# Two windowed attention blocks on eight cores: attention in another order, the projected bias off the vector load, last four heads opened early

## The chip, the cores and the metric

The kernel runs on all eight cores of one Trainium2 chip. Each core takes one of the eight images and runs both layers on it, without a word to the others. The metric is the device time of the slowest core, in microseconds (us).

## The reference, cut to what matters

Both layers have the same form (the second with another epsilon). An image has 16 x 16 tokens of 192 channels, 12 heads of 16 channels. The windows are 14 x 14, so the image is padded to 28 x 28 and cut into four windows, most of whose keys are padding.

```python
shortcut = x
win = windows_14x14(pad(layer_norm(x)))            # 4 windows of 196 tokens
q, k, v = split_heads(win @ qkv_w + qkv_b)
attn = (q * scale) @ k.T + rel_h[:, :, :, :, None] + rel_w[:, :, :, None, :]
out = softmax(attn, axis=-1) @ v
x = shortcut + crop(out @ proj_w + proj_b)
x = x + gelu(layer_norm(x) @ fc1_w + fc1_b) @ fc2_w + fc2_b
```

## The kernel before, in words

A core keeps its 256 tokens in SBUF as two tiles of 128. Nothing is scheduled by a planner: each engine has a queue written out by hand, and semaphores join the queues, so the order of the calls at the end of each engine's function is the order of the work. Padded keys of a window are not multiplied out; their maxima and sums are found for 60 padded places (`pads_*`) and brought to the tokens by a product with a one-hot matrix (`scatter`).

The stages of a layer on TensorE (PE) are: transposes of the normalised tokens, products for q, k and v, products of q with the relative positions (`rel_products`), transposes for the pads, and then a wait for loads that copy q, k and the relative terms into `q_stack` and `k_stack` (`stacked`). In these stacks one product gives scores with both relative terms and the window mask in them. Products are split in a rounded high part (float32r) and a low part. Between them stand fills (`fill`), products of zeros that nothing reads.

Scores are computed twice. `by_query` makes them for a pair of heads, query by query, into bank AB or CD; VectorE (DVE) takes row maxima, in turn from both (`row_maxima`). When two pairs of a quad of four heads are through, `tops` takes the maximum with that of the pads, GpSimd (POOL) splits it in two parts (`top_parts`; quad 2 on VectorE), TensorE transposes the parts (`top_transposes`), and ScalarE (ACT) or VectorE negates them into `neg_t`. `by_key` makes the scores of one head again, key by key, and adds the negated tops by a product with `sel`; ScalarE's `exp` reads that bank. A head takes two products for the scores and two for the tops. Which bank a head uses stands in `key_banks`; a bank is free for the next head when `exp` has read it. Then follow products with v (`times_v`), denominators, reciprocals, the projection, the second normalisation and the MLP.

The bias of v goes through the projection: `v_bias_projected` multiplies it with `wp` and adds the row `proj_b` out of `vectors`, a load that spreads rows over 128 partitions. Its result lies in bank G, as do the tops of quad 0, so these wait until ScalarE has copied it. In layer 0 `wp` and `vectors` are loaded by SyncE (SP) behind the stacking loads.

In the queues below, `bank_g<-wp,columns` and `bank_g<-vectors,ident` are that bias, L921 is `by_query`, L932 `top_transposes`, L950 and L954 the two kinds of `by_key`, L696 `row_maxima`, L898 `scatter`, L813 a fill, L507 `exp`, L966 `times_v`, L610 the start of a normalisation.

Of the kernel before, what the change touches and what calls it, by code (L numbers as in the profile page):

```python
# [67 lines left out]
R_N1W, R_N1B, R_N2W, R_N2B, R_PROJ, R_FC2, VECTORS = 0, 1, 2, 3, 4, 5, 6  # L68
# [6 lines left out]
FILL_ROW, FILL_START, FILL_PADS, FILL_STACK, FILL_QUERY, FILL_NORM, FILL_SPLIT, FILL_REL = 4, 5, 4, 2, 1, 8, 1, 1  # L75


def build(nc, x, layers, const, out):
# [3 lines left out]
    with ExitStack() as ctx:  # L82
# [16 lines left out]
        sel = sb("sel", [P, QUAD], F32R)  # L99
        norm1_row, ones = sb("norm1_row", [P, 2 * D]), sb("ones", [P, P])  # L100
        rows = sb("rows", [P, TWICE * TOK])
# [36 lines left out]
        pack_max, pack_sum = sb("pack_max", [64, HEADS]), sb("pack_sum", [64, HEADS])  # L138
        pad_t = sb("pad_t", [P, 2, TILES, HEADS])
# [4 lines left out]
        neg_top = [sb(f"neg_top{g}", [P, TILES, P]) for g in range(QUADS)]  # L144
# [6 lines left out]
        hid = sb("hid", [P, MC, TOK])  # L151

# [12 lines left out]
        pad_banks, scatter_banks = (B, E), (F, H)  # L165
        pair_scores, key_banks, tops_banks, av_banks = (AB, CD), (E, F, E, F, A, E, F, A, E, F, A, E), (G, G, C), (H, G, F)
# [3 lines left out]
        pads_qb = scatter_banks[0][0:PADT, 0:HEADS]  # L170
        scattered = [bank[:, TOK:TOK + TILES * HEADS].rearrange("p (a h) -> p a h", h=HEADS) for bank in scatter_banks]
# [10 lines left out]
        s_rest = sem("stack_rest_zeroed")  # L182
        s_rows, s_row, s_zeroed, s_ones, s_spread = (sem(n) for n in ("rows_loaded", "norm1_row_loaded", "norm1_row_zeroed", "ones_set", "norm1_row_spread"))
# [32 lines left out]
        def _(sp):  # L216
# [17 lines left out]
            norm1, others = slice(R_N1W, R_N2W), slice(R_N2W, VECTORS)  # L234
# [3 lines left out]
            sp.dma_start(rows[:, :], const["rows"]).then_inc(s_rows, 16)  # L238
# [17 lines left out]
            for l in range(LAYERS):  # L256
# [16 lines left out]
                if l == 0:  # L273

                    load_wp(0)
                    load_vectors(0, others, s_vec)
# [5 lines left out]
                    load_vectors(1, others, s_vec)  # L282
# [8 lines left out]
        def _(pool):  # L291
            pool.memset(minus_half[:, :], -0.5).then_inc(s_half, 1)
# [8 lines left out]
            def make_constants():  # L301
                pool.memset(v_ones[:, :, :, HD:HD + 1], 1.0).then_inc(s_set, 1)
                pool.memset(v_ones[:, :, :, HD + 1:VW], 0.0).then_inc(s_set, 1)
                pool.memset(pack_max[:, :], NEG).then_inc(s_set, 1)
                pool.memset(pack_sum[:, :], 0.0).then_inc(s_set, 1)
                for g in range(QUADS):
                    pool.memset(neg_top[g][:, :, :], 0.0).then_inc(s_neg0, 1)
# [129 lines left out]
        def _(act):  # L437
# [100 lines left out]
            for l in range(LAYERS):  # L538
# [23 lines left out]
                for h in range(HEADS):  # L562
# [4 lines left out]
                    if h == 2:  # L567
                        pads_out(l, 1)
# [629 lines left out]
```

## Time and profile before

| | us |
|---|---|
| median of 3 runs | 115.41 (115.4 to 116.1) |
| the profiled execution | 115.89 |
| its span on the slowest core, 7 | 114.0 |
| spans of the other cores | 111.9 to 113.2 |
| PE busy in the span | 100.6 (88%) |
| DVE, ACT, POOL busy | 59.3, 40.0, 29.4 |

The time of a run is that of the slowest core. The profile is one execution, and its span runs from the first to the last instruction. Products are pipelined and their ends are modelled, so the distance between the starts of two of them tells more than the duration of one. The clock that TensorE was granted has two levels, 2.4 GHz (shown as 1.00) and 1.2 GHz (0.50).

### The profile page before, as it was taken

Reading aid. Unit: us, or ns where it says so; the run is one execution under the profiler, and the core shown is the slowest. Engines: PE = TensorE matmul, PEld = TensorE weight load, DVE = VectorE, ACT = ScalarE, POOL = GpSimd, SP = SyncE. Lnnn points to the kernel's source line nnn. Section 1 sums busy time; section 2 is a strip of 40 time slices with the busy share of each in tenths; the row PEclk is TensorE's granted clock in tenths of the full one; section 3 lists DMA queues with packets and bytes.
Section 4 is the critical chain, followed back from the end, with each engine's and each line's share of the span. In section 5 each row is a group of like instructions: output and inputs, shape, how many; then the busy total and the mean of one; then the engine's idle time right before and its main releaser. Section 6 shows DMA issues by size and latency. Waiting matters only on the chain.

```text
span 114.0 us, 1996 instructions; the slowest of 8 cores (111.9 to 114.0 us)
## 1 busy us (share of the span) xinstructions
PE 100.6 (88%) x745; PEld 80.1 (70%) x745; DVE 59.3 (52%) x156; ACT 40.0 (35%) x93; POOL 29.4 (26%) x61
## 2 busy tenths in 40 slices
PE   6689998840999999998999799988979999989990
PEld 1338994340989976875997389944969787949990
DVE  2466524580067575657974745256895515684001
ACT  1543324200014874602544442142117863303611
POOL 7599622400045000006940110225140000020000
PEclk9999999999558999999999999999999999999999
DMA  2847797848997850000000006952000000000002
GB/s 67 178 160 218 169 298 203 237 144 274 250 261 207 323 176 0 0 0 0 0 6 0 3 0 182 270 139 70 0 0 0 6 0 0 3 0 0 6 0 69
DMA packets 7336, 11.17 MB, mean 98 GB/s; under 512 B 997, under 2 KB 4198, under 8 KB 7326
## 3 DMA queue, kind: packets, MB, share of 16 engines
q1 hardware_dynamic: 6392, 9.80, 29.8%
q10 hardware_dynamic: 934, 1.24, 4.1%
q8 instruction: 6, 0.10, 0.4%
q14 instruction: 4, 0.03, 0.1%
HBM read 6.26 MB, written 0.20 MB: 57 GB/s over the span
## 4 chain that ended last, share of the span: by engine, by line
PE 33%; issue 32%; DMA 12%; DVE 8%; POOL 8%; ACT 2%; SPq 1%; POOLq 1%; DVEq 0%
PE bank_cd L873 7%; DMA vectors<-in_vectors 7%; PE bank_g L807 5%; PE bank_cd L1032 3%; PE bank_ab L807 3%; DVE row_max L696 3%; DMA q_stack<-rel_hi 3%; POOL w_hi L337 2%; PE bank_h L813 2%; DMA norm_row<-in_vectors 2%; PE bank_ab L921 2%; POOL rel_heads L313 2%; PE bank_e L807 2%; PE bank_h L807 2%; PE bank_cd L1041 1%
## 5 line engine op out<-in xcount | busy, mean ns | idle before, releaser
L813 PE MATMUL bank_h<-blank 128*128 128x512 bf16 x55 | 16.9, 429 | 1.6 <-DVE blank L748 1.0
L299 POOL TENSOR_TENSOR norm_rstd<-norm_var,minus_half 128x2 f32<-128x2 f32 x4 | 2.8, 699 | 35.4 <-DVE norm_var L616 35.4
L696 DVE TENSOR_REDUCE row_max<-bank_ab 128x4 f32<-128x1024 f32 x6 | 7.3, 1224 | 8.4 <-PE bank_ab L921 8.4
L813 PEld LDWEIGHTS bank_h<-blank 128*128 128x128 bf16 x55 | 5.6, 106 | 8.2 <-issue 3.7
L873 PEld LDWEIGHTS bank_cd<-q_full,rel_heads 96*84 96x84 f32 x112 | 9.8, 156 | 0.4
L873 PE MATMUL bank_cd<-q_full,rel_heads 96*84 96x32 f32 (+1 forms) x112 | 9.7, 242 | 0.0
L1032 PE MATMUL bank_cd<-w,hid 128*128 128x192 f32 x48 | 8.8, 326 | 0.0
L696 DVE TENSOR_REDUCE row_max<-bank_cd 128x4 f32<-128x1024 f32 x6 | 7.3, 1218 | 2.6 <-PE bank_cd L921 2.6
L1032 PEld LDWEIGHTS bank_cd<-w,hid 128*128 128x128 f32 x48 | 7.7, 190 | 0.0
L448 ACT ACTIVATE xn_hi<-bank_ab 128x256 fp32r<-128x256 f32 x8 | 2.8, 384 | 13.6 <-PE bank_ab L821 13.6
L807 PE MATMUL bank_g<-wp,columns 128*128 128x192 f32 x12 | 3.5, 446 | 4.5 <-DMA vectors<-in_vectors 4.5
L507 ACT ACTIVATE probs<-bank_e 128x480 f32<-128x480 f32 x10 | 5.7, 571 | 4.7 <-PE bank_e L954 4.7
L661 DVE TENSOR_TENSOR rel_lo<-bank_cd,rel_hi 84x512 fp32r<-84x512 f32 x4 | 2.7, 686 | 8.6 <-ACT rel_hi L471 8.6
L807 PEld LDWEIGHTS bank_g<-wp,columns 128*128 128x128 f32 x12 | 2.7, 258 | 4.6 <-issue 4.5
L471 ACT ACTIVATE rel_hi<-bank_cd 84x512 fp32r<-84x512 f32 x4 | 2.4, 594 | 9.8 <-PE bank_cd L873 9.8
L921 PE MATMUL bank_ab<-k_stack,q_stack 128*128 128x256 f32 x24 | 5.5, 358 | 0.0
L950 PE MATMUL bank_e<-q_stack,k_stack 128*128 128x224 f32 (+1 forms) x20 | 5.5, 298 | 0.0
L954 PE MATMUL bank_e<-neg_t,sel 128*128 128x224 f32 (+1 forms) x20 | 5.2, 278 | 0.0
L813 PE MATMUL bank_e<-blank 128*128 128x512 bf16 x16 | 5.2, 385 | 0.0
L407 POOL TENSOR_TENSOR x_pb<-x,proj_bias 128x384 f32<-128x384 f32 x2 | 2.0, 1000 | 11.7 <-ACT proj_bias L491 11.7
L921 PEld LDWEIGHTS bank_ab<-k_stack,q_stack 128*128 128x128 f32 x24 | 4.3, 229 | 0.9 <-issue 0.7
L1005 PE MATMUL bank_cd<-wp,att 128*128 128x192 f32 x24 | 4.8, 335 | 0.0
(214 smaller groups left out, 254.1 us busy)
## 6 DMA issues: line engine op xcount, KB each, us to landing
w_in<-in_fc_w SPq DMA_DIRECT2D x2, 768.0 KB, 10.8
qkv_in<-in_qkv_w SPq DMA_DIRECT2D x6, 192.0 KB, 7.4
w<-in_fc_w SPq DMA_DIRECT2D x2, 576.0 KB, 12.2
k_stack<-rows SPq DMA_DIRECT2D x4, 192.0 KB
q_stack<-q_hi SPq DMA_DIRECT2D x4, 192.0 KB, 4.3
k_stack<-k_hi ACTq DMA_DIRECT2D x4, 192.0 KB, 4.7
vectors<-in_vectors SPq DMA_DIRECT2D x2, 384.0 KB, 9.7
q_stack<-rel_lo SPq DMA_DIRECT2D x4, 168.0 KB
```

The costliest lines, as they stand in the source:

```text
L299: pool.tensor_tensor(norm_rstd[i][:, :], norm_var[i][:, :], minus_half[:, :], ALU.pow).then_inc(n_rstd[i], 1)
L448: act.activation(xn_hi[i][:, :, tok], norm_t[a][:, 0:TOK].rearrange("p (c t) -> p c t", c=2), ACT.Copy).then_inc(n_hi[i], 1)
L507: act.activation(probs[h][:, :], key_banks[h][:, 0:NEAR + TOK], ACT.Exp).then_inc(s_ex, 1)
L696: dve.tensor_reduce(row_max[:, 2 * p:2 * p + 2, :].rearrange("p h a -> p (h a)"), pair_scores[p % 2][:, :].rearrange("p (x t) -> p x t", t ...
L807: last = pe.matmul(dst, lhs, rhs, start=(opens and i == 0), stop=(closes and i == len(pairs) - 1))
L813: pe.matmul(bank[:, :], blank[:, :], blank[:, 0:1].broadcast_to([P, 512]), start=True, stop=True)
L873: last = pe.matmul(dst[:, :, at, :], rel_heads[l][:, w, WS - 1 - i:OFFS - i, :] .rearrange("p k h -> p (k h)"), grid[:, :, at, :], start=T ...
L921: last = pe.matmul(pair_scores[p % 2][:, at:at + TOK], q_stack[0:P, h, a * P:(a + 1) * P], k_stack[0:P, h, :], start=True, stop=True)
L950: pe.matmul(dst, k_stack[0:P, h, c * P:(c + 1) * P], q_stack[0:P, h, 0:count], start=True, stop=False)
L954: last = pe.matmul(dst, sel[:, h % QUAD:h % QUAD + 1].broadcast_to([P, P]), neg_t[g][:, 0:count], start=False, stop=True)
L1005: last = pe.matmul(summed[a][:, 0:D], att[g][:, a * P:(a + 1) * P], wp[l][:, g, :], start=False, stop=(g == QUADS - 1))
L1032: last = pe.matmul(summed[a][:, 0:D], hid[:, m, a * P:(a + 1) * P], w2[l][:, m, :], start=False, stop=(m == MC - 1), skip_group_check=True)
```

## The change: what it does

- `proj_b` of layer 0 comes with the first row that is loaded (`first_row`, three rows in one partition, zeros elsewhere) and is spread by a product with ones. `v_bias_projected` waits for `vectors` in layer 1 only. In layer 0 it stands behind the fourth score pair, in layer 1 ahead of `stacked`.
- The maxima and sums of the pads lie in one tile `pack` and go through one `scatter` and one copy instead of two each; `pads_total` moves ahead of the second row maximum.
- `by_key` is split in `by_key_open` (both score products) and `by_key_close` (both products with the tops). Heads 8 to 11 get banks B, C, D and E; all four are opened ahead of the tops of quad 2, which now use bank G, and closed behind the first part of the products with v.
- The sixth score pair moves ahead of head 2. The tops are transposed by a product with a rounded identity (`ident_r`), a float32r product, instead of a transpose.
- Fills: two instead of four among a layer's relative products, none in the score stretch.
- The start: `first_row` is zeroed by GpSimd instead of VectorE and loaded ahead of `ident`; the constant `rows` lie in `hid`. GpSimd splits the tops of quad 0 ahead of adding the projected bias.

```diff
-R_N1W, R_N1B, R_N2W, R_N2B, R_PROJ, R_FC2, VECTORS = 0, 1, 2, 3, 4, 5, 6
+R_N1W, R_N1B, R_PROJ, R_N2W, R_N2B, R_FC2, VECTORS = 0, 1, 2, 3, 4, 5, 6
...
-pair_scores, key_banks, tops_banks, av_banks = (AB, CD), (E, F, E, F, A, E, F, A, E, F, A, E), (G, G, C), (H, G, F)
+pair_scores, key_banks, tops_banks, av_banks = (AB, CD), (E, F, E, F, A, E, F, A, B, C, DD, E), (G, G, G), (H, G, F)
...
@@ SyncE
-load_vectors(0, others, s_vec)
+load_vectors(0, others[0], s_vec)
...
@@ GpSimd
+pool.memset(first_row[:, :], 0.0).then_inc(s_zeroed, 1)
...
+top_parts(l, 0)
 add_proj_bias(l)
-top_parts(l, 0)
...
@@ ScalarE
+act.wait_ge(s_zeroed, 1)
+act.dma_start(first_row[0:1, :], layers[0]["vectors"][R_N1W:R_PROJ + 1, :].rearrange("(o r) d -> o (r d)", o=1)).then_inc(s_row, 16)
 act.dma_start(ident[:, :], const["ident"]).then_inc(s_ident, 16)
...
+act.activation(ident_r[:, :], ident[:, :], ACT.Copy).then_inc(s_identr, 1)
...
-pads_out(l, 0)
-proj_bias_out(l)
+if l > 0:
+    proj_bias_out(l)
+pads_out(l)
+if l == 0:
+    proj_bias_out(l)
...
@@ VectorE
 row_maxima(l, 0)
+if l == 0:
+    dve.wait_ge(s_set, 4)
+pads_total(l)
 row_maxima(l, 1)
 tops(l, 0)
 row_maxima(l, 2)
-if l == 0:
-    dve.wait_ge(s_set, 4)
-pads_total(l)
...
@@ TensorE
-            def scatter(l, j):
+            def scatter(l):
+                pe.wait_ge(s_misc, 16)
+                pe.wait_ge(s_pt0, l + 1)
+                pe.wait_ge(s_ptot, l + 1)
+                for a in range(TILES):
+                    last = pe.matmul(scattered[:, a, :, :], onehot[:, a * P:(a + 1) * P], pack[0:SPREAD, :, :],
...
-                    last = pe.transpose(tops_t[g][:, a * P:(a + 1) * P], neg_top[g][:, a, :], ident[:, :])
+                    last = pe.matmul(tops_t[g][:, a * P:(a + 1) * P], neg_top[g][:, a, :], ident_r[:, :], start=True, stop=True)
...
+            def by_key_open(l, h):
...
+                elif before:
+                    pe.wait_ge(s_ex, HEADS * l + before[-1] + 1)
+                elif key_banks[h] is A or key_banks[h] is B:
+                    pe.wait_ge(s_rmax, PAIRS * (l + 1) - 1)
                 else:
+                    pe.wait_ge(s_rmax, PAIRS * (l + 1))
                 for c, (at, count) in enumerate(((0, NEAR), (NEAR, TOK))):
+                    pe.matmul(key_banks[h][:, at:at + count], k_stack[0:P, h, c * P:(c + 1) * P], q_stack[0:P, h, 0:count],
+                              start=(c == 0), stop=False, skip_group_check=True)
+
+            def by_key_close(l, h):
+                g = h // QUAD
+                if h % QUAD == 0:
+                    pe.wait_ge(s_negt, QUADS * l + g + 1)
+                    pe.wait_ge(s_sel, 1)
+                for at, count in ((0, NEAR), (NEAR, TOK)):
+                    last = pe.matmul(key_banks[h][:, at:at + count], sel[:, h % QUAD:h % QUAD + 1].broadcast_to([P, P]),
+                                     neg_t[g][:, 0:count], start=False, stop=True, skip_group_check=True)
...
             def v_bias_projected(l):
                 pe.wait_ge(s_wp[l], 16)
-                pe.wait_ge(s_vec[l], 16)
+                pe.wait_ge(s_klo, GROUPS * l + 1)
+                if l > 0:
+                    pe.wait_ge(s_vec[l], 16)
+                bias = (ones[:, :], first_row[:, 2 * D:3 * D]) if l == 0 else (ident[:, :], vectors[l][:, R_PROJ, :])
...
                     rel_products(l, w, 0)
                     v_products(l, w)
-                    fill(FILL_REL, E)
                     rel_products(l, w, 1)
-                    fill(FILL_REL, E)
+                    if w == 0:
+                        fill(FILL_REL, E)
```

TensorE's queue in layer 0, from the scatter to the tops of quad 0, before (rows with what each waits for; `x2` and `x3` are repeats):

```order
L898 MATMUL bank_f<-pack_max,misc 128x12 [waits misc_loaded,pads_top]
L898 MATMUL bank_f<-pack_max,misc 128x12
L807 MATMUL bank_g<-wp,columns 128x192 [waits other_vectors_loaded0,wp_loaded0]
L807 MATMUL bank_g<-wp,columns 128x192 x2
L807 MATMUL bank_g<-vectors,ident 128x192
L921 MATMUL bank_ab<-k_stack,q_stack 128x256 [waits row_max]
L921 MATMUL bank_ab<-k_stack,q_stack 128x256 x3
L813 MATMUL bank_h<-blank 128x512
L921 MATMUL bank_cd<-k_stack,q_stack 128x256 [waits row_max]
L921 MATMUL bank_cd<-k_stack,q_stack 128x256 x3
L932 MATMUL bank_g<-ident,neg_top 128x128 [waits proj_bias,top_parts0]
```

and in the change:

```order
L898 MATMUL bank_f<-pack,misc 128x24 [waits pads_total,pads_top,misc_loaded]
L898 MATMUL bank_f<-pack,misc 128x24
L921 MATMUL bank_ab<-k_stack,q_stack 128x256 [waits row_max]
L921 MATMUL bank_ab<-k_stack,q_stack 128x256 x3
L921 MATMUL bank_cd<-k_stack,q_stack 128x256 [waits row_max]
L921 MATMUL bank_cd<-k_stack,q_stack 128x256 x3
L809 MATMUL bank_g<-wp,columns 128x192 [waits k_lo,wp_loaded0]
L809 MATMUL bank_g<-wp,columns 128x192 x2
L809 MATMUL bank_g<-first_row,ones 128x192
L933 MATMUL bank_g<-ident_r,neg_top 128x128 [waits proj_bias,ident_rounded,top_parts0]
```

The bias product moved behind two score pairs, lost its wait for the load of the other vectors, and the scatter gained one for the pads' total.

TensorE's queue in layer 1, between the second pad transposes and the fills of `stacked`, before:

```order
L887 MATMUL bank_e<-ident,rel_pads 60x84 [waits pads_taken]
L887 MATMUL bank_e<-ident,rel_pads 60x84
L813 MATMUL bank_h<-blank 128x512 [waits k_hi_stacked,q_hi_stacked,k_lo]
L813 MATMUL bank_h<-blank 128x512
L813 MATMUL bank_h<-blank 128x512 [waits k_lo_stacked,q_lo_stacked]
```

and in the change:

```order
L889 MATMUL bank_e<-ident,rel_pads 60x84 [waits pads_taken]
L889 MATMUL bank_e<-ident,rel_pads 60x84
L809 MATMUL bank_g<-wp,columns 128x192 [waits k_lo,other_vectors_loaded1,wp_loaded1]
L809 MATMUL bank_g<-wp,columns 128x192 x2
L809 MATMUL bank_g<-vectors,ident 128x192
L815 MATMUL bank_h<-blank 128x512 [waits k_hi_stacked,q_hi_stacked]
```

In layer 1 the bias product moved ahead of all the fills and their waits, from its old place behind the scatter.

TensorE's queue around the tops of quad 2, from head 7 on, before (`neg_t,sel` are the products with the tops, `probs,v_ones` those with v):

```order
L950 MATMUL bank_ab<-q_stack,k_stack 128x224 [waits probs]
L954 MATMUL bank_ab<-neg_t,sel 128x224
L950 MATMUL bank_ab<-q_stack,k_stack 128x256
L954 MATMUL bank_ab<-neg_t,sel 128x256
L932 MATMUL bank_cd<-ident,neg_top 128x128 [waits neg_t,top_parts2]
L932 MATMUL bank_cd<-ident,neg_top 128x128
L966 MATMUL bank_h<-probs,v_ones 32x256 [waits probs]
L966 MATMUL bank_h<-probs,v_ones 32x256 x3
L950 MATMUL bank_e<-q_stack,k_stack 128x224 [waits probs]
L954 MATMUL bank_e<-neg_t,sel 128x224 [waits sel_rounded,neg_t]
```

and in the change, from head 9 on:

```order
L950 MATMUL bank_cd<-q_stack,k_stack 128x224 [waits row_max]
L950 MATMUL bank_cd<-q_stack,k_stack 128x256
L950 MATMUL bank_cd<-q_stack,k_stack 128x224 [waits row_max]
L950 MATMUL bank_cd<-q_stack,k_stack 128x256
L950 MATMUL bank_e<-q_stack,k_stack 128x224 [waits probs]
L950 MATMUL bank_e<-q_stack,k_stack 128x256
L933 MATMUL bank_g<-ident_r,neg_top 128x128 [waits neg_t,ident_rounded,top_parts2]
L933 MATMUL bank_g<-ident_r,neg_top 128x128
L975 MATMUL bank_h<-probs,v_ones 32x256 [waits probs]
L975 MATMUL bank_h<-probs,v_ones 32x256 x3
L959 MATMUL bank_ab<-neg_t,sel 128x224 [waits sel_rounded,neg_t]
L959 MATMUL bank_ab<-neg_t,sel 128x256
```

The score products of the last four heads moved ahead of the top products of quad 2; behind the first products with v only the products with the tops are left.

## Rows read from the trace of the kernel before

**Rows 1.** The view of the cores: span and mean granted clock.

```profile
core 2: 113.2 us, clock 0.970
...
core 7: 114.0 us, clock 0.970
```

**Rows 2.** The chain that ended last, core 7: start us, us, what.

```profile
20.61 7.91 DMA vectors<-in_vectors
...
28.65 2.90 PE bank_g L807 x8
...
72.92 0.23 PE bank_e L813
```

**Rows 3.** Timeline, layer 0, core 7: start us, us, engine, line, what [idle before].

```profile
22.45 0.71 PE L921 MATMUL bank_ab<-k_stack,q_stack 128*128 128x256 f32 x4
23.00 0.64 PE L921 MATMUL bank_cd<-k_stack,q_stack 128*128 128x256 f32 x4
...
28.65 2.26 PE L807 MATMUL bank_g<-wp,columns 128*128 128x192 f32 x6 [4.48 <-DMA vectors<-in_vectors]
...
50.29 0.69 DVE L610 BATCH_NORM_STATS2 norm_s<-bank_cd 128x6 f32<-128x192 f32 x2 [0.68 <-PE bank_cd L1005]
```

**Rows 4.** Stretches, core 7: us, busy us by engine, granted clock, DMA share, GB/s.

```profile
24.20:28.00 3.80, 0.00 (x0) 0.00 (x0) 1.52 (x3) 0.19 (x1) 0.00 (x0) 1.00 0.70 232
28.00:34.80 6.80, 6.15 (x22) 5.79 (x23) 2.36 (x3) 0.72 (x2) 1.33 (x3) 0.50 0.95 256
34.80:41.00 6.20, 6.20 (x55) 5.57 (x54) 3.54 (x9) 4.50 (x11) 1.80 (x3) 1.00 0.82 271
...
78.60:100.00 21.40, 20.66 (x180) 17.79 (x179) 12.69 (x30) 9.70 (x22) 2.29 (x7) 1.00 0.01 1
```

**Rows 5.** Timeline, layer 1 around the first score pairs, core 7.

```profile
76.48 1.47 PE L813 MATMUL bank_h<-blank 128*128 128x512 bf16 x6
...
78.67 0.71 PE L921 MATMUL bank_ab<-k_stack,q_stack 128*128 128x256 f32 x4
...
79.42 1.23 DVE L696 TENSOR_REDUCE row_max<-bank_ab 128x4 f32<-128x1024 f32 x1 [0.61 <-PE bank_ab L921]
...
80.32 1.24 PE L807 MATMUL bank_g<-wp,columns 128*128 128x192 f32 x6
...
80.56 1.21 DVE L696 TENSOR_REDUCE row_max<-bank_cd 128x4 f32<-128x1024 f32 x1
...
81.59 0.77 PE L921 MATMUL bank_ab<-k_stack,q_stack 128*128 128x256 f32 x4
...
83.54 0.21 DVE L691 TENSOR_REDUCE pack_sum<-pad_w 60x12 f32<-60x48 f32 x1
```

**Rows 6.** Timeline, layer 1, heads by key and the end of attention, core 7.

```profile
84.78 0.26 PE L950 MATMUL bank_e<-q_stack,k_stack 128*128 128x224 f32 x1
...
85.24 0.26 PE L950 MATMUL bank_f<-q_stack,k_stack 128*128 128x224 f32 x1
...
91.70 0.57 ACT L507 ACTIVATE probs<-bank_e 128x480 f32<-128x480 f32 x1 [0.76 <-PE bank_e L954]
...
94.84 1.02 PE L966 MATMUL bank_f<-probs,v_ones 128*32 128x256 f32 x16
...
100.01 0.69 DVE L610 BATCH_NORM_STATS2 norm_s<-bank_cd 128x6 f32<-128x192 f32 x2 [0.69 <-PE bank_cd L1005]
```

**Rows 7.** The view of `wp`, core 7, 19 to 25 us: issue, us to landing.

```profile
L228 SPq DMA_DIRECT2D wp<-in_proj_w x1: 572/572/572, 20.0 to 20.0; - x1
...
DMA to landing us min/median/max: 4.3/4.3/4.3
```

**Rows 8.** The view of `w_in`, core 7, 19 to 25 us.

```profile
L231 SPq DMA_DIRECT2D w_in<-in_fc_w x1: 429/429/429, 21.1 to 21.1; - x1
...
DMA to landing us min/median/max: 9.5/9.5/9.5
```

**Rows 9.** Timeline of core 2, layer 0, first score pair.

```profile
23.33 0.71 PE L921 MATMUL bank_ab<-k_stack,q_stack 128*128 128x256 f32 x4 [0.24 <-issue]
```

More of the change, by code:

```diff
@@ L151, in build @@
         hid = sb("hid", [P, MC, TOK])
+        rows = hid[:, 0:TWICE, :].rearrange("p m t -> p (m t)")
         def flat(t):
@@ L931, in top_transposes @@
                 for a in range(TILES):
-                    last = pe.transpose(tops_t[g][:, a * P:(a + 1) * P], neg_top[g][:, a, :], ident[:, :])
+                    last = pe.matmul(tops_t[g][:, a * P:(a + 1) * P], neg_top[g][:, a, :], ident_r[:, :], start=True, stop=True)
                 last.then_inc(s_tt, 1)
-            def by_key(l, h):
-                g = h // QUAD
+            def by_key_open(l, h):
+                before = [i for i in range(h) if key_banks[i] is key_banks[h]]
                 if h == 0:
@@ L990, in v_bias_projected @@
                 pe.wait_ge(s_wp[l], 16)
-                pe.wait_ge(s_vec[l], 16)
+                pe.wait_ge(s_klo, GROUPS * l + 1)
+                if l > 0:
+                    pe.wait_ge(s_vec[l], 16)
+                bias = (ones[:, :], first_row[:, 2 * D:3 * D]) if l == 0 else (ident[:, :], vectors[l][:, R_PROJ, :])
                 products(bias_bank[:, 0:D], [(columns[l][:, C_VB + g:C_VB + g + 1].broadcast_to([P, P]), wp[l][:, g, :])
-                                             for g in range(QUADS)] + [(ident[:, :], vectors[l][:, R_PROJ, :])]).then_inc(s_pbp, 1)
+                                             for g in range(QUADS)] + [bias]).then_inc(s_pbp, 1)
             def projection_start(l):
                 pe.wait_ge(s_xpb, l + 1)
-                pe.wait_ge(s_rmax, PAIRS * (l + 1))
+                pe.wait_ge(s_ex, HEADS * (l + 1) - 1)
                 for a in range(TILES):
@@ L1063, in _ @@
                 by_query(l, 1)
-                scatter(l, 0)
-                v_bias_projected(l)
+                scatter(l)
                 by_query(l, 2)
-                fill(FILL_QUERY, H)
                 by_query(l, 3)
+                if l == 0:
+                    v_bias_projected(l)
                 top_transposes(l, 0)
-                fill(FILL_QUERY, H)
                 by_query(l, 4)
@@ L1073, in _ @@
                 by_key(l, 1)
-                scatter(l, 1)
+                by_query(l, 5)
                 by_key(l, 2)
-                by_query(l, 5)
                 top_transposes(l, 1)
-                by_key(l, 3)
-                by_key(l, 4)
-                by_key(l, 5)
-                by_key(l, 6)
-                by_key(l, 7)
+                for h in range(3, 8):
+                    by_key(l, h)
+                for h in range(8, HEADS):
+                    by_key_open(l, h)
                 top_transposes(l, 2)
                 times_v(l, 0, ((1, NEAR, TOK),))
-                by_key(l, 8)
-                by_key(l, 9)
-                by_key(l, 10)
-                by_key(l, 11)
+                for h in range(8, HEADS):
+                    by_key_close(l, h)
                 times_v(l, 0, ((0, 0, NEAR),))
@@ L1165 @@
         proj[:, :HD] = a["proj_w"].reshape(QUADS, QUAD, HD, D).transpose(1, 2, 0, 3)
[L1166 removed]
+        vectors = np.stack([a[k] for k in ("n1_w", "n1_b", "proj_b", "n2_w", "n2_b", "fc2_b")])
         layer = dict(qkv_w=qkv, fc1_w=chunks(a["fc1_w"]), proj_w=proj.reshape(P, QUADS, D), columns=cols,
```

104 lines of the change are left out of this document (41 added, 63 removed).

## The prediction

> **What bounds the kernel now.** I read the view of the cores first [rows 1]. The slowest core has a span of 114.0 us, the profiled execution took 115.89 us, so 1.89 us lie around the span. Core 2, with the same work, has 113.2, so something in the span depends on luck.
>
> The chain that ended last names it [rows 2]: for 7.91 us it follows the load of `vectors`, from 20.61 us, and hands over to the bias product into bank G at 28.65. The timeline shows the same from TensorE's side [rows 3]: in layer 0 the bias product sat 4.48 us until that load landed. Everything behind it in TensorE's queue waited too, the third score pair first, and so did VectorE's row maxima.
>
> The stretches show what came after [rows 4]. From 24.2 to 28.0 us TensorE issued nothing at a granted clock of 1.00 (2.4 GHz); from 28.0 to 34.8 it worked at 0.50 (1.2 GHz); from 34.8 at 1.00 again. Layer 1 does the same attention without the wait. From first score pair to second normalisation, layer 0 takes 50.29 - 22.45 = 27.84 us [rows 3], layer 1 takes 100.01 - 78.67 = 21.34 us [rows 5, 6]. The 6.50 us between them are the 4.48 of the wait and 2.02 of the low clock. TensorE is busy for 20.66 of 21.40 us in layer 1 [rows 4]: there the order of TensorE's queue is the bound, not a load.
>
> **The change part by part.** *The projected bias in layer 0.* It no longer reads `vectors`: its fifth operand is the third part of a row that is loaded at the start, and it waits only for `wp`. It also moves behind the fourth score pair. `wp` lands 4.3 us after its issue at 20.0 [rows 7], at 24.3. I build the new time of the product from layer 1's rows, where no load disturbs them:
> - The first score pair starts one fill earlier (below): 22.45 - 0.23 = 22.2.
> - VectorE's first row maximum starts 0.75 later (78.67 to 79.42), the next operation 1.14 after that (79.42 to 80.56), and there `pads_total` now stands, 0.21 [rows 5]: 24.3. The second row maximum ends 1.21 later, 25.5, and frees the fourth score pair, which takes 0.55 (22.45 to 23.00 [rows 3]): 26.1.
> - The bias product needs `wp` from 24.3, so it doesn't wait. It takes 80.32 to 81.59, 1.27 us [rows 5]: 27.4.
> - The tops of quad 0 share bank G with it and wait for ScalarE's copy. I estimate 0.5; a copy of 480 columns takes 0.57 [rows 6]. Then come the top products (0.24, below) and the fifth score pair (0.55), and the first key product starts at 28.7.
>
> In the old kernel layer 1 needs 100.01 - 84.78 = 15.23 us from there to the normalisation [rows 6]; the new tail takes 0.6 less (below), 14.6. So layer 0 reaches it at 43.3 against 50.29: **7.0 us gained**. The cover for this is the 1.8 us between `wp` landing and its use. If `wp` landed as late as `vectors` did (28.5), 2.4 of the 7.0 would go back.
>
> What is late next? The normalisation's own vectors land at about 28.5, long before 43. `w_in` lands 9.5 us after 21.1 [rows 8], at 30.6; its rounding on GpSimd and the subtraction on VectorE follow. VectorE would reach that subtraction at about 35, and GpSimd has over 4 us for one cast: no wait, but it stands in VectorE's queue ahead of the copies that the end needs.
>
> *The projected bias in layer 1* goes ahead of the stacking waits. Their fills stay. The second pad transposes end, one fill earlier, at 76.48 - 0.23 = 76.25 [rows 5]; 1.27 of bias and eight fills of 0.22 (six of them span 1.47 with the end of the last [rows 5]) follow, so the first score pair starts at 79.3 instead of 78.67: 0.6 lost. In return the 1.27 us no longer stand between the second and third pair.
>
> *One scatter for two.* It now waits for `pads_total`, behind the first row maximum; queued behind it on TensorE are score pairs three to six, and VectorE waits for these. By the steps above layer 1's second row maximum starts at 79.3 + 0.75 + 1.14 + 0.21 = 81.4, the third 1.14 later and behind the tops of quad 0 (an estimate of 0.2, as `pads_total` takes 0.21), at 82.75; it ends at 84.0, the fifth pair takes 0.55, and the first key product starts at 84.5 against 84.78 [rows 6]: **0.3 gained**, with the 0.6 paid. Two things could still hold this back, the scatter's own length and the tops' way through GpSimd. The bounds are a loss of 0.6 (all of the earlier start is eaten) and a gain of 0.9 (none of the 0.6 counts).
>
> *The last four heads.* From the first key product to the third product with V the old queue takes 94.84 - 84.78 = 10.06 us [rows 6]. A head takes 0.46 (84.78 to 85.24). Out of this stretch goes the second scatter, as long as a score pair, 0.55; its copy also leaves ScalarE's queue between the exponentials. Heads 8 to 11 now have four banks of their own, so their first halves are done before the tops of quad 2 arrive; after those only half a head, 0.23, stands ahead of the ninth exponential, which started at 91.70 after ScalarE's 0.76 us idle [rows 6]. Against this, the four openings (0.92) now stand ahead of the top products in the queue, and head 4 waits 0.3 for its negated tops with both halves behind. I take **0.6 gained per layer**, near the row of what is removed; the bounds are 0 (openings in front cost what the closings save) and 1.2 (the sixth score pair, one head earlier, brings the last maximum forward and all of it counts).
>
> *Tops by rounded products.* Two products for two transposes, with 128 columns each. The price lies between nothing and half of a score pair of four rounded 256-column products, 0.28; I took 0.24 once, on the path of quad 0, as the transposes were near it.
>
> *Fewer fills.* Of four fills of 0.23 [rows 2] among the relative products two go. One stood ahead of the last products that the stacking loads wait for: 0.23 earlier per layer, counted above. The two fills of the score stretch stood in waits or in a queue that now waits for VectorE; I count nothing for them. But fills also keep TensorE active. In the rows the low clock follows one idle stretch of 4.48 us and none of the other waits; the longest idle stretch that I find in the new order is some 1.2 us, between second pair and scatter. The Trainium skill (TensorE: Matmul & The Clock Gate, "What's actually happening") says that the array's clock follows how busy TensorE has lately been, and that throttled is its resting state. By the row the sum stays; by the rule a sparser stretch could fall as well, and that is a rival below.
>
> *The start.* The row's memset goes to GpSimd, the row's load ahead of `ident`'s. GpSimd, ScalarE's queue and `ident` have slack there; I count nothing, and 0.3 either way for the range. The rounded identity on ScalarE lies in its wait for the pads.
>
> **The sum.** Core 7: 7.0 + 0.3 + 0.6 = 7.9, so 114.0 - 7.9 = 106.1 us. But the slowest core need not stay the same: the wait for `vectors` hid when each core's stacks landed. Core 2 starts its first score pair at 23.33, 0.88 later than core 7 [rows 9], and had a span of 113.2 [rows 1]; with the same steps it would end at up to 107.0. I take the middle, 106.6. With 1.89 around it that is 108.5 for an execution like the profiled one, which took 0.48 more than the median of the runs, 115.41. So the median should be **108.0 us**.
>
> **The rivals.**
> - *The clock falls again.* For it: score pairs without fills, and a wait for the scatter. Against: nothing but the 4.48 us wait was followed by it. One such stretch cost 2.0 us (above), in one layer: 110.0.
> - *Another load takes the place.* `wp`, or layer 0's `w_in`, comes later when the transfers shift. For it: the engines move 232 GB/s in that stretch [rows 4], and landings differ by core. Against: 1.8 us of slack and more. `wp` as late as `vectors`: 2.4 back, 110.4.
> - *The new order is worth nothing by itself.* The bias ahead of the stacks costs its 0.6, openings cost what closings save: 0.6 lost in layer 1 and 0.6 in layer 0's tail instead of gains, that is 108.0 + 0.9 + 0.6 + 0.6 = 110.1. The wait would still be gone.
> - *The change doesn't do what it says*: layer 0 still waits for a load of that length. The listed waits of the bias product in the new order hold no `vectors`, so this has almost no room: 115.
> - *Slower.* Without the fills TensorE runs at 1.2 GHz through the attention of both layers. One stretch of 6.8 us at 0.50 cost 2.0; the 7.9 gained are lost from four such stretches on. All of the 43 us of attention would cost 12: 120.
>
> **How the numbers follow.** Chances: forecast 0.66, clock 0.10, another load 0.06, order worth nothing 0.12, no effect 0.03, slower 0.03. The forecast's own spread is 106.4 to 109.3 (tail 0 to 1.2 per layer, layer 1's start -0.6 to 0.9, the start 0.3, which core is last 0.9). The range reaches to the rivals near 110: 106.4 to 110.4. A measurement of this kernel can tell about 1% from no change. Faster by over 1% are the first four cases, 0.94; 0.03 each for the others.
>
> **What would show it.** Right: TensorE's wait in front of the bias product in layer 0 is gone and the granted clock is 1.00 all the way from 7.5 us; layer 0 from first score pair to normalisation takes about 21 us, layer 1 about 20; layer 1's first score pair comes about 0.6 later relative to the second pad transposes than before. Wrong: a stretch of 0.50 after 20 us, a wait of over 1 us for `wp` or `w_in`, or a tail from first key product to normalisation of 15 us or more.

## The result, and the profile after

The changed kernel takes 112.38 us (median of 4 runs, 111.63 to 112.92) against 115.75 beside it: a ratio of 0.968, with an interval of 0.960 to 0.976. It is faster, but by 3.4 us instead of the 7.4 of the forecast, and above the range of 106.4 to 110.4. The ratios here, and the counts below, leave out executions in which one die or the whole run lagged; with them in, the falls per core execution change by 0.05 at most, but for e2 (0.71 to 0.91).

The cores of the profiled execution (112.54 us) differ by 4.3 us, where those of the old kernel differed by 2.1 (111.9 to 114.0). One line for each core, span and mean granted clock:

```profile
core 0: 110.7 us, clock 0.954
core 1: 106.7 us, clock 0.984
core 2: 107.1 us, clock 0.982
core 3: 106.4 us, clock 0.984
core 4: 107.4 us, clock 0.997
core 5: 108.3 us, clock 0.984
core 6: 110.2 us, clock 0.968
core 7: 108.4 us, clock 0.984
```

Cores 1 to 4 end at 106.4 to 107.4, near where the forecast put its cores (106.1 to 107.0). Core 0 ends 4 us later. I read one of the first kind, core 3. Its timeline (start us, us, engine, line, what, idle before) has the steps of the prediction:

```profile
22.25 0.71 PE L921 MATMUL bank_ab<-k_stack,q_stack 128*128 128x256 f32 x4
...
24.50 0.59 PE L898 MATMUL bank_f<-pack,misc 61*128 61x24 f32 x4 [1.07 <-DVE pack L694]
...
25.59 0.68 PE L921 MATMUL bank_cd<-k_stack,q_stack 128*128 128x256 f32 x4
26.11 1.14 PE L809 MATMUL bank_g<-wp,columns 128*128 128x192 f32 x6
...
28.86 0.39 PE L950 MATMUL bank_e<-q_stack,k_stack 128*128 128x224 f32 x2
...
43.43 0.69 DVE L613 BATCH_NORM_STATS2 norm_s<-bank_cd 128x6 f32<-128x192 f32 x2 [0.68 <-PE bank_cd L1014]
...
69.19 0.33 PE L889 MATMUL bank_e<-ident,rel_pads 84*60 84x84 f32 x2 [0.42 <-POOL rel_pads L360]
...
72.33 0.83 PE L921 MATMUL bank_ab<-k_stack,q_stack 128*128 128x256 f32 x4
...
77.86 0.39 PE L950 MATMUL bank_e<-q_stack,k_stack 128*128 128x224 f32 x2
```

The wait of 4.48 us [rows 3] is gone: the bias product starts at 26.11 straight behind the fourth score pair. Layer 0 takes 43.43 - 22.25 = 21.18 us from first score pair to normalisation (27.84 before). Layer 1 reaches its normalisation at 92.44, 20.11 behind its first score pair (21.34 before). From the first score pair of layer 0 to the end such a core takes 84.15 us (106.4 - 22.25; cores 1, 2 and 4 give the same within 0.02).

What sets core 0 apart stands in its stretches (us, then busy us of TensorE, weight loads, VectorE, ScalarE and GpSimd with counts, granted clock, DMA share, GB/s):

```profile
24.90:28.30 3.40, 3.40 (x16) 3.37 (x16) 2.91 (x4) 0.21 (x1) 0.40 (x2) 0.56 0.97 214
69.20:72.60 3.40, 3.29 (x13) 2.05 (x12) 2.17 (x10) 1.06 (x4) 1.16 (x4) 0.57 0.50 148
...
80.00:83.40 3.40, 3.40 (x16) 3.40 (x17) 2.35 (x3) 1.15 (x3) 0.55 (x3) 0.51 0.00 0
```

Three times the granted clock falls to 0.50 (1.2 GHz) for some 3.4 us: from the third score pair of layer 0 on, behind the relative products of layer 1, and among its heads by key. In [rows 4] there was one low piece, behind the wait. The chain that ended last, on core 0, runs through the first two:

```profile
24.27 0.23 DVE pack L694
...
24.63 0.59 PE bank_f L898 x4
25.22 1.01 PE bank_ab L921 x4
26.24 0.85 PE bank_cd L921 x4
27.09 2.20 PE bank_g L809 x8
...
69.46 1.67 PE bank_e L815 x4
...
71.41 2.24 PE bank_g L809 x8
```

No row of `vectors` is in it, as in [rows 2] with its 7.91; but the bias products take 2.20 and 2.24 us, where 1.27 was forecast from [rows 5], and four fills 1.67 instead of 0.9. This is one of the signs that the prediction named for being wrong: a stretch of 0.50 after 20 us.

Which core falls, and where, differs. On core 3 it falls behind layer 0's relative products:

```profile
14.10:17.50 3.40, 3.40 (x40) 3.27 (x39) 0.69 (x1) 0.77 (x2) 0.61 (x2) 1.00 1.02 266
17.50:20.90 3.40, 3.30 (x11) 1.33 (x12) 2.16 (x9) 1.14 (x6) 0.88 (x3) 0.54 0.82 235
```

That costs nothing, because the first score pair waits for the stacking loads anyway: core 3 ends first of all. On core 7 it falls once, at 77.9, and layer 1's attention takes 21.51 us instead of 20.11:

```profile
75.27 0.59 PE L898 MATMUL bank_f<-pack,misc 61*128 61x24 f32 x4 [1.06 <-DVE pack L694]
...
77.85 1.22 PE L921 MATMUL bank_ab<-k_stack,q_stack 128*128 128x256 f32 x4 [0.29 <-DVE row_max L699]
78.87 0.63 PE L950 MATMUL bank_e<-q_stack,k_stack 128*128 128x224 f32 x2
79.30 0.63 PE L959 MATMUL bank_e<-neg_t,sel 128*128 128x224 f32 x2
```

A fall in the score stretch costs 1.4 to 1.6 us (core 0, layer 0: 22.77 instead of 21.18), one behind layer 1's relative products 1.0 on core 0 (18.80 from the normalisation ahead of the layer to its first score pair instead of 17.82).

### The profile page after: what moved, and what is told of

The parts are those of the page before. It is cut to its first block, busy times and chain, and to the rows that moved or that the text cites. A ratio compares the mean times of both kernels' runs of the same rounds, so it can differ in the third digit from the quotient of the medians.

```text
span 110.7 us, 1964 instructions; the slowest of 8 cores (106.4 to 110.7 us)
## 1 busy us (share of the span) xinstructions
PE 99.0 (89%) x729; PEld 79.3 (72%) x729; DVE 58.8 (53%) x155; ACT 39.7 (36%) x92; POOL 29.6 (27%) x62
## 4 chain that ended last, share of the span: by engine, by line
PE 36%; issue 33%; POOL 9%; DMA 8%; DVE 7%; ACT 2%; POOLq 1%; ACTq 0%; DVEq 0%
PE bank_cd L875 8%; PE bank_g L809 6%; DMA ident<-c_ident 5%; PE bank_cd L1041 4%; PE bank_ab L809 3%; DVE row_max L699 3%; DMA q_stack<-rel_hi 3%; PE bank_ab L921 3%; POOL w_hi L338 3%; PE bank_e L815 2%; PE bank_h L815 2%; PE bank_e L809 2%; POOL rel_heads L314 2%; PE bank_h L809 2%; PE bank_ab L823 1%
## 5 line engine op out<-in xcount | busy, mean ns | idle before, releaser
L815 PE MATMUL bank_h<-blank 128*128 128x512 bf16 x51 | 13.7, 401 | 1.5 <-DVE blank L751 1.0
L815 PEld LDWEIGHTS bank_h<-blank 128*128 128x128 bf16 x51 | 5.0, 102 | 7.4 <-issue 1.8
L508 ACT ACTIVATE probs<-bank_e 128x480 f32<-128x480 f32 x8 | 4.6, 575 | 3.6 <-PE bank_e L959 3.6
L823 PE MATMUL bank_ab<-ident,xn 128*128 128x128 f32 x16 | 2.9, 295 | 2.4 <-DMA ident<-c_ident 1.3
L823 PEld LDWEIGHTS bank_ab<-ident,xn 128*128 128x128 f32 x16 | 1.6, 140 | 4.7 <-DVE xn L630 4.3
L921 PE MATMUL bank_cd<-k_stack,q_stack 128*128 128x256 f32 x24 | 4.6, 322 | 0.0
L508 ACT ACTIVATE probs<-bank_ab 128x480 f32<-128x480 f32 x6 | 3.4, 572 | 3.1 <-PE bank_ab L959 2.8
L359 POOL TENSOR_TENSOR rel_pads<-rel_hi,rel_lo 84x56 f32<-84x56 f32 x4 | 1.3, 334 | 11.7 <-DVE rel_lo L664 11.7
L596 DVE TENSOR_TENSOR w_lo<-w_in,w_hi 128x768 fp32r<-128x768 f32 x4 | 4.3, 1104 | 0.0
```

The lines of the kernel that those rows point to most:

```text
L508: act.activation(probs[h][:, :], key_banks[h][:, 0:NEAR + TOK], ACT.Exp).then_inc(s_ex, 1)
L596: dve.tensor_tensor(w1_lo[l][:, c, :], w1_in[l][:, c, :], w1_hi[l][:, c, :].bitcast(F32), ALU.subtract).then_inc(s_w1lo, 1)
L815: pe.matmul(bank[:, :], blank[:, :], blank[:, 0:1].broadcast_to([P, 512]), start=True, stop=True)
L823: last = pe.transpose(norm_t[a][:, c * P:(c + 1) * P], xn[i][:, a, c * LO:c * LO + P], ident[:, :])
L921: last = pe.matmul(pair_scores[p % 2][:, at:at + TOK], q_stack[0:P, h, a * P:(a + 1) * P], k_stack[0:P, h, :], start=True, stop=True)
```

## The experiments

A fall is a stretch at a granted clock of 0.50. **Theory A**: the missing fills let the clock fall, place by place. **Theory B**: the new order with its wait ahead of the scatter does it. One stretch of 3.4 us at 0.50 takes 0.0155 off the mean clock of a span near 108 us, so the falls of every core in every run can be counted from the mean clocks, a longer stretch as two; their places are seen only in the profiled execution. The medians are over all runs.

| kernel | median us | ratio (interval) | falls / core executions | mean span of cores without a fall |
|---|---|---|---|---|
| old, beside them (26 runs) | 115.1 to 115.4 | | 267 / 208 | 110.6 |
| changed | 112.38 | 0.968 (0.960 to 0.976) | 33 / 24 | 107.8 (3 cores) |
| e1, all fills back | 110.93 | 0.966 (0.960 to 0.972) | 3 / 32 | 107.8 |
| e2, fills of the score stretch back | 111.11 | 0.965 (0.959 to 0.971) | 17 / 24 | 107.5 |
| e3, fills of the relative products back | 111.42 | 0.968 (0.961 to 0.976) | 19 / 32 | 107.7 |
| e4, old with few fills | 114.84 | 0.996 (0.993 to 0.999) | 111 / 72 | 110.3 (4 cores) |
| e5, relative fills, and fills in the scatter's wait | 109.77 | 0.950 (0.945 to 0.956) | 0 / 32 | 107.3 |
| e6, two relative fills, fills in waits | 111.13 | 0.963 (0.956 to 0.970) | 16 / 32 | 107.6 |
| e7, old with layer 0's bias moved | 110.53 | 0.958 (0.952 to 0.964) | 0 / 32 | 108.3 |
| e8, layer 1's bias in the scatter's wait | 111.53 | 0.964 (0.955 to 0.972) | 20 / 24 | 106.3 |
| e9, both waits filled, relative fills | 109.23 | 0.947 (0.942 to 0.951) | 0 / 48 | 106.6 |
| e10, e7 with few fills | 110.75 | 0.959 (0.952 to 0.964) | 15 / 32 | 108.1 |
| e11, e9 without relative fills | 110.85 | 0.956 (0.949 to 0.964) | 48 / 24 | 106.8 (4 cores) |

### Which fills (e1 to e3)

```diff
 e1: both pieces; e2: only the second (FILL_REL as changed); e3: only the first
-                    rel_products(l, w, 1)
-                    if w == 0:
-                        fill(FILL_REL, E)      # 2
+                    fill(FILL_REL, E)          # 1
+                    rel_products(l, w, 1)
+                    fill(FILL_REL, E)
...
                 by_query(l, 2)
+                fill(FILL_QUERY, H)
...
                 top_transposes(l, 0)
+                fill(FILL_QUERY, H)
```

> The changed kernel with the old kernel's six fills per layer back in their places (one after each half of the relative products and one behind the third and the top products of quad 0), everything else as changed. Theory A, missing fills let the clock fall: no core falls to 0.50 any more after 17 us, every core's mean clock is 0.98 or more, and the time is that of the undisturbed cores, 106.4 to 107.4 in the span, plus two fills of 0.23 on the path and 1.9 around the span: 108.5 to 109.5. Theory B, the new order and its waits (the scatter, the missing load) let it fall: still two or three falls on the slowest core, a mean clock of 0.95 to 0.97 there, and 112.4.

> The changed kernel with only the two fills of the score stretch back. Theory A: the falls at about 25 and 80 us go, those at 17.5 and 69 us, behind the relative products, stay; one fall less on the slowest core, 110.5 to 111. Theory B: as the changed kernel, 112.4.

> The changed kernel with only the four fills among the relative products of a layer back. Theory A: the falls at 17.5 and 69 us go, those at 25 and 80 us in the score stretch stay; 110.5 to 111. Theory B: as the changed kernel, 112.4.

Measured: 110.93, 111.11 and 111.42. With all fills the falls are all but gone (3 in 32 core executions); the seven cores of the profiled execution without one lie between 107.3 and 107.8. My 109.5 at most was too low all the same. In each of three runs one core still fell, and the fills themselves cost 0.25 in layer 1 (18.06 against 17.81 from normalisation to first score pair) and 0.37 in layer 0 (21.55 against 21.18). The fourth run had no fall and took 110.56: there the last core ended at 108.8, where I had taken the early cores of the changed kernel, 106.4 to 107.4. The fall in the profiled execution, on core 0 from 26 us on, lay in layer 0's score stretch (23.17 instead of 21.55), where the fills were back. So fills make a fall rare there, not impossible.

e2 and e3 came to 0.1 and 0.4 us above the 110.5 to 111 of theory A, well below the 112.4 of theory B. Each kind of fill guards its own place. With the relative fills alone (e3) no core fell behind the relative products of layer 1, where core 0 of the changed kernel had fallen, and five of eight fell in that layer's score stretch. Core 0 of e3, the stretch ahead of that fall and the fall:

```profile
69.20:72.60 3.40, 2.98 (x17) 2.07 (x17) 2.19 (x10) 1.43 (x5) 1.74 (x7) 1.00 0.35 105
74.20:77.60 3.40, 2.22 (x14) 1.86 (x14) 3.25 (x5) 0.27 (x2) 0.98 (x3) 1.00 0.00 0
77.60:81.00 3.40, 3.20 (x15) 3.20 (x16) 2.58 (x4) 1.13 (x3) 0.75 (x3) 0.51 0.00 0
```

TensorE was busy for 2.22 of 3.40 us ahead of the fall, with no idle piece over 1.06. With the score-stretch fills alone (e2) cores 4 to 7 took 20.08 to 20.11 us for layer 1's attention, so none of them fell there; core 4 fell behind layer 1's relative products (18.79). Theory A holds in place. It doesn't say why the old order needed so few.

### The old order with few fills (e4)

```diff
-                    fill(FILL_REL, E)          # 1
                     rel_products(l, w, 1)
-                    fill(FILL_REL, E)
+                    if w == 0:
+                        fill(FILL_REL, E)      # 2
...
-                fill(FILL_QUERY, H)            # both
```

> The old kernel with the fills of the changed one: two among a layer's relative products, none in the score stretch. Theory A: falls of the clock in layer 1 as well, at 1.5 to 2 us each: 116.5 to 118. Theory B: layer 1 keeps its clock of 1.00, the time is 115.4 less up to 0.5 for the fills that are gone: 115.0.

114.84: slightly faster than the old kernel, theory B's number. Layer 1's attention took 21.28 to 21.39 us on all eight cores of the profiled execution, so in the old order the missing fills alone brought no fall there. Behind layer 0's relative products, though, cores 5 and 6 fell (clocks of 0.50 and 0.52 from 18.0 and 18.8 us on), where no core of the old kernel's profiled execution did. Neither theory is right alone. **Theory C** is A and B together: the new order has an idle stretch ahead of the scatter (1.07 us), where the old one had the bias product and a scatter without that wait; fills used to stand close behind. Its test is to fill that stretch.

### Filling the stretch (e5, e6, e8)

```diff
 e5: relative fills as in e3; e6: FILL_REL as changed, FILL_PADS 6 for 4; both:
                 by_query(l, 1)
+                fill(FILL_SCATTER, H)          # 4
                 scatter(l)
...
 e8: fills as changed, and
-                if l > 0:
-                    v_bias_projected(l)
                 stacked(l)
                 by_query(l, 0)
                 by_query(l, 1)
+                if l > 0:
+                    v_bias_projected(l)
                 scatter(l)
```

> The changed kernel with the four fills among the relative products of a layer, none behind the third pair and the top products of quad 0, but four fills (0.9 us) in the wait of 1.06 us ahead of the scatter, in both layers. Theory A1, that idle stretch lets the clock fall at 25 and 80 us: these falls go, at no cost, as the stretch is idle anyway; a core takes first score pair + 84.4, the latest first score pair is near 23.5, so 107.9 in the span and 109.7. Theory A2, what stands behind the scatter decides (the two places that had a fill): falls at 25 and 80 us stay, as with the relative fills alone, 111.4.

> The changed kernel with four fills in the wait ahead of the scatter, and six instead of four fills ahead of the second pad transposes, where TensorE waits 0.42 us as well; the relative products keep the change's two fills. Theory A1: falls at 25 and 80 us go. If the fills ahead of the pad transposes guard the place behind the relative products as those between them do, the falls at 17.5 and 69 us go too, and the time is 109.5 (first score pair 23.5 + 84.15, 1.83 around it); if not, these stay on two or three cores, at 1.0 for the one in layer 1: 110.5.

> The changed kernel with layer 1's projected bias (1.27 us) between the second score pair and the scatter, in the idle stretch, instead of ahead of the stacking waits. Fills as changed. From second normalisation to first score pair of layer 1 17.0 instead of 17.8, attention 20.1 to 20.5: 0.4 to 0.8 gained on an undisturbed core. Theory A1, the idle stretch lets the clock fall: falls at 80 us go, those at 25 and 69 us stay, 111 to 111.5. Theory A2: falls at 80 us stay, 112.

e5 came to 109.77, as theory A1 said (109.7), with no fall in 32 core executions. The four fills stand in the idle time and delay nothing: attention takes 21.17 to 21.22 and 20.08 to 20.11 us on all cores. Core 0, a stretch as above:

```profile
74.40:77.80 3.40, 3.14 (x19) 2.06 (x16) 3.26 (x5) 0.21 (x1) 0.89 (x3) 1.00 0.00 0
77.80:81.20 3.40, 3.12 (x27) 3.12 (x28) 3.30 (x5) 1.91 (x5) 0.84 (x3) 1.00 0.00 0
```

3.14 of 3.40 busy instead of 2.22, and the clock stays at 1.00.

e6 missed both of my cases, 109.5 and 110.5: no core of the profiled execution fell in the score stretch, but two fell behind layer 1's relative products, at 1.4 us each (19.24 against 17.81). Fills ahead of the pad transposes don't do what fills between the relative products do. The latest first score pair came at 24.07 us, and that adds to the time too.

e8 fills the stretch with work instead. Cores 4 to 7 show 16.91 to 17.04 us to layer 1's first score pair and 20.17 to 20.20 for its attention, 0.7 to 0.8 less in all than the changed kernel (17.82 and 20.10), and no fall in that layer; the cores without a fall have spans of 106.3 in the mean. Falls elsewhere stayed, as expected, and they set the time: 111.53, against 111 to 111.5 for theory A1.

### The load's wait alone (e7, e10)

```diff
-        norm1_row, ones = sb("norm1_row", [P, 2 * D]), sb("ones", [P, P])
+        norm1_row, ones = sb("norm1_row", [P, 3 * D]), sb("ones", [P, P])
...
                 scatter(l, 0)
-                v_bias_projected(l)
+                if l > 0:
+                    v_bias_projected(l)
...
                 by_query(l, 3)
+                if l == 0:
+                    v_bias_projected(l)        # waits for vectors in layer 1 only
...
-                add_proj_bias(l)
                 top_parts(l, 0)
+                add_proj_bias(l)               # GpSimd
 e10: also the fills of e4
```

> The old kernel with one part of the change alone: layer 0's projected bias reads its row from the first row, doesn't wait for the vectors and stands behind the fourth score pair (and GpSimd splits the tops of quad 0 before it adds that bias). All fills, scatters, key banks as before. Theory: the wait and the low clock behind it were all that layer 0 lost, so its attention takes 21.4, as layer 1's 21.34; a core takes first score pair + 85.1, 108.6 with the latest first pair at 23.5, and the time is 110.4: five of the 3.0 to 3.5 us that the whole change gave, with room, as no core's clock falls. Rival: the clock falls without that wait as well, or another load takes the place: 112 to 113.

> The old kernel with layer 0's projected bias off the vectors and behind the fourth score pair, and the changed kernel's two fills per layer instead of six. Old order otherwise, with the bias of layer 1 and two scatters between the score pairs. Theory C, missing fills and the new order's idle stretch together let the clock fall: falls at the relative products alone, 17.5 and 69 us, about 0.5 per core as with fills in the scatter's wait; 110.5 to 111. Theory A, missing fills alone do it: falls at 25 and 80 us as well, 1.4 per core and two or three on the slowest, 112.

One part of the change gives 110.53 (forecast 110.4): 4.6 us below the old kernel, more than the whole change (the runs, 110.12 to 111.23, lie below the 111.63 to 112.92 of the changed kernel), and no fall in 32 core executions. (The "five" in what was expected is the distance to 115.4.) That the total came out as forecast is in part luck, as two misses cancel. Layer 0's attention takes 21.86 to 21.89 us (forecast 21.4): the tops of quad 0 wait until ScalarE has copied the bias out of bank G, so on core 1 their products start 5.70 us behind the first score pair, against 4.24 in layer 1. Layer 1's attention takes 20.81 to 20.83 instead of 21.34: there nothing differs but the order on GpSimd, which now splits the tops of quad 0 ahead of adding the bias, one operation of 1.00 us.

e10 came to 110.75, as theory C said, and speaks for it: with the changed kernel's few fills in the old order there were 15 falls in 32 core executions. Places are known for the three in the profiled execution: all stood behind the relative products, and none in the 16 score stretches of its cores, where the changed kernel had five. So in the score stretch it takes both, the idle piece and the missing fills; behind the relative products the missing fills do it alone.

### The version that beats both kernels, and the dose (e9, e11)

```diff
 e9: relative fills as in e3, and
-                if l > 0:
-                    v_bias_projected(l)
                 stacked(l)
                 by_query(l, 0)
                 by_query(l, 1)
+                if l == 0:
+                    fill(FILL_SCATTER, H)      # 4
+                else:
+                    v_bias_projected(l)
                 scatter(l)
 e11: as e9, FILL_REL = 0
```

> The changed kernel with both waits ahead of the scatter filled, in layer 0 with four fills, in layer 1 with the projected bias (which stood ahead of the stacking waits), and the four fills among the relative products of a layer. Theory A1: no falls of the clock, as with fills in both; a core takes first score pair + 83.6 (84.4 there, less 0.83 that the move of the bias gave), with the latest first pair at 23.5 107.1 in the span and 108.9. If the bias in the wait let the clock fall where fills did not: 110.5.

> As the kernel with the bias and the fills in the scatter's waits, but no fill at all among the relative products, where that has four and the change two. Theory A: the falls at 17.5 and 69 us come back, on more cores than the 0.5 per core with two fills; each costs 1.0 in layer 1; undisturbed 83.1 behind the first score pair, the slowest core 107.6 in the span, 109.4. Rival, these falls have nothing to do with the fills there: as rare as with four, and 0.5 faster than with four, 108.4.

e9 takes 109.23 us (forecast 108.9), 5.3% less than the old kernel, without a fall in 48 core executions. Its timeline on core 7, the slowest, shows the bias where TensorE used to wait:

```profile
74.08 0.64 PE L921 MATMUL bank_cd<-k_stack,q_stack 128*128 128x256 f32 x4
74.55 1.14 PE L809 MATMUL bank_g<-wp,columns 128*128 128x192 f32 x6
75.53 0.49 PE L809 MATMUL bank_g<-vectors,ident 128*128 128x192 f32 x2
75.94 0.62 PE L898 MATMUL bank_f<-pack,misc 61*128 61x24 f32 x4
```

e11 gives the dose at the relative products: 0 falls in 48 core executions with four fills, 15 and 16 in 32 with two (e10, e6), 48 in 24 with none. These counts are of the whole kernel; of the falls in the profiled executions all of e10 and e6, and 17 of 18 in e11, stood among or behind the relative products. The four fills stand one by one in four places, the two together in one, so number and place are not told apart. Core 1 of e11:

```profile
13.10:16.50 3.40, 3.40 (x43) 3.35 (x41) 0.69 (x1) 0.59 (x1) 0.60 (x2) 1.00 0.97 279
16.50:19.90 3.40, 3.40 (x14) 1.47 (x15) 1.88 (x9) 1.44 (x5) 0.67 (x3) 0.53 0.87 238
...
67.40:70.80 3.40, 3.40 (x18) 1.69 (x17) 1.55 (x7) 1.14 (x3) 0.60 (x2) 0.57 0.73 203
```

The stretch ahead of the fall reads as busy from end to end (3.40 of 3.40), with 43 small products. So the busy time that showed the thin place in the score stretch doesn't show this one. The rival (falls as rare as with four, 108.4) is out; 110.85 is more than my 109.4, as several cores fell two to four times. But most falls in layer 1 cost less than the 1.0 that I took: with no bias product ahead of the stacks, core 1 needs 16.78 us from the normalisation to layer 1's first score pair. Core 6 of e11, whose one fall was in layer 0 and cost nothing, needs 16.52 and ends at 105.7. e9 needs 17.16 to 17.28: the fills cost some 0.7 us, and are worth it.

## Why the prediction was wrong, by its own steps

- **Layer 0, +7.0: right behind the first score pair.** Forecast: first score pair 22.2, end of the fourth 26.1, first key product 28.7, normalisation 43.3. Measured on core 3: 22.25, 26.11 (the start of the bias product), 28.86, 43.43. That `wp` would not be waited for held too. The start of 22.2 was luck of core 3: core 7, for which it was forecast, started at 22.85, and the mean over the eight cores is 22.8 against 22.7 before. The fill that is gone brought TensorE forward (its fills behind the second pad transposes start at 19.81 on core 7, 20.08 before), but not the load that the last fills ahead of the first score pair wait for (22.05 against 21.89).
- **The tail, 0.6 per layer: right.** From first key product to normalisation 92.44 - 77.86 = 14.58 us, against 15.23 [rows 6] and a forecast of 14.6. Which of its parts gave it, no run tells apart.
- **Layer 1's start, 0.3 gained: too high.** From normalisation to normalisation layer 1 takes 49.01 us on core 3 (43.43 to 92.44), against 49.72 before (50.29 to 100.01 [rows 3, 6]): 0.71 gained, of which the tail has 0.65. So 0.1 was left. The later start cost 0.5, near the 0.6 of the forecast (28.90 from normalisation to first score pair, 28.38 before). But the way from there to the first key product shortened by 0.58 (77.86 - 72.33 = 5.53, against 84.78 - 78.67 = 6.11 [rows 5, 6]) and not by 0.9.
- **Which core is last: mis-sized by 1.0.** I took the middle, 106.6, between a core like 7 and core 2 [rows 9]. Once no load's wait stands behind it, the first score pair decides which core is last of the eight. In the profiled execution that was core 6 at 23.47, which gives 107.6 without falls (23.47 + 84.15); in other profiled executions it came as late as 24.32 (e10). The latest of eight is what had to be forecast, not the middle.
- **Time around the span: 0.4 short.** I took 0.48 off because the profiled execution lay above the median. But that was the late load of its slowest core (27.84 us for layer 0's attention, 25.28 to 26.71 on the others); around the span lie 1.84 us in the changed kernel, as before.
- **Fewer fills, "I count nothing for them": this is the step that failed.** "By the row the sum stays" was the wrong choice: the one row with a low clock stood behind an idle stretch of 4.48 us, and I read from it that shorter ones are safe, in an order that kept its fills. Core 0's falls made 110.7 of 106.5 (22.38 + 84.15) and set the time: 3.1 us over the 107.6. e5, with the same order and no falls, measures it on whole runs: 112.38 - 109.77 = 2.6, and 2.9 with the 0.25 that its own fills cost. The old kernel beside them differed too; by the two ratios (0.968 and 0.950) it is 2.0 and 2.3.

The three misses, 1.0, 0.4 and 3.1, are the 4.5 us between the forecast and the profiled execution (112.54). The rival "the clock falls again" named the mechanism and even the place, the wait between second pair and scatter. Its chance of 0.10 was too small, and its price too: it counted one stretch in one layer, where three places in eight cores are at risk and the slowest counts.

The Trainium skill (TensorE: Matmul & The Clock Gate, "A second HAM failure mode: psum-queue depth-cycling") describes short idle pieces between groups of products, not one long one, that make the clock swing between its two levels. The score stretch agrees where it fell (core 0 of e3: 2.22 us busy of 3.40, idle pieces of 1.06 and less, then 0.51); behind the relative products the rows show no idle pieces (3.40 of 3.40). For this forecast that would have been a better rule than the row.

**The other rivals.** Another load: not seen; no wait for `wp` on core 3. The order worth nothing: false on cores without a fall, but not by much; against e10, the bias of layer 0 moved with as few fills, a core without a fall gains 0.4 to 0.7 behind its first score pair (84.15 against 108.1 - 23.32 = 84.8 on core 1), and all of that in layer 0 (21.18 against 21.81 to 21.83): in layer 1 the early bias eats what the tail gives. No effect and slower: false.

**Still open** is why a given core falls in one execution and not in the next. Core 7 of the changed kernel fell at 77.9; core 4 of the same execution, with the same queue, did not. The stretch ahead of that place and the one from it on:

```profile
74.90:78.30 3.40, 2.23 (x15) 1.89 (x15) 3.26 (x6) 0.47 (x2) 1.18 (x3) 1.00 0.00 0
78.30:81.70 3.40, 3.40 (x28) 3.28 (x28) 3.30 (x4) 1.95 (x6) 0.56 (x3) 1.00 0.00 0
```

As little work ahead of it, 2.23 of 3.40 us, and no fall.

## What to carry to other kernels

Before taking fills or work out of TensorE's queue, list the idle pieces and thin stretches of the new order and put independent work into them; where none is left, fills in a wait can do it, at no cost here (e5). With eight cores under one time, price a risk by the chance that any core meets it, and forecast the latest core. And try the parts of a change alone: here one of them gave more than the whole.

## What the runs showed of the hardware

- The granted clock fell to 0.50 without a long idle stretch: behind 2.22 busy us of 3.40, with the longest idle piece 1.06 us (core 0 of e3), though 2.23 of 3.40 on core 4 of the changed kernel brought none; and behind 3.40 us that read as fully busy but held 40 and more small products (core 3 of the changed kernel, e11).
- Most falls lasted some 3.4 us, some twice that (core 2 of e11, 67.0 to 73.8). The price of a short one depended on the place: mostly 0 behind layer 0's relative products, 1.4 to 1.6 us in the score stretch. Behind layer 1's relative products it was 1.0 to 1.4 where the bias product stood ahead of the stacks (changed kernel, e6), and 0.3 to 0.7 where it did not (e8, e10, e11).
- Which cores fall differed from run to run: from 0 to 3 falls on the cores of one execution of the changed kernel.
- The first score pair of layer 0 started between 22.25 and 23.47 us on the cores of one execution, behind the same stacking loads, and as late as 24.32 in another kernel with the same loads (e10).
